# Second expert layer's first chunk sorted by expert, and the first attention's TensorE loop written out

### What does this kernel compute?

```python
h = _L0_tok_ref(x, ...)                                   # patches -> 256
h = h + _L0_attn_ref(_layernorm(h), Wq, Wk, Wv, Wo)       # 16 heads of 64, causal, + its own input
h = h + _L0_ffn_ref(_layernorm(h), ...)                   # 7 experts, top 2, and a shared one
h = h + _L1_attn_ref(_layernorm(h), ...)                  # compressed q/k/v, rope, 16 heads of 16
h = h + _L1_ffn_ref(_layernorm(h), ...)                   # 16 experts, top 4 out of the best 2 of 4 groups

def _L1_ffn_ref(x, router_weight, router_bias, w_gate, w_up, w_down):
    def _route(xf, router_weight, router_bias):
        scores = jax.nn.sigmoid(xf @ router_weight.T)
        s_choice = scores + router_bias
        sg = s_choice.reshape(T, N_GROUP, per_group)
        group_scores = lax.top_k(sg, 2)[0].sum(-1)
        _, gidx = lax.top_k(group_scores, TOPK_GROUP)
        gmask = jnp.zeros((T, N_GROUP), dtype=bool).at[jnp.arange(T)[:, None], gidx].set(True)
        masked = jnp.where(gmask[:, :, None], sg, NEG_INF).reshape(T, E)
        _, topk_idx = lax.top_k(masked, TOP_K)
        w = jnp.take_along_axis(scores, topk_idx, axis=1)
        w = w / (w.sum(-1, keepdims=True) + 1e-20) * ROUTED_SCALE
        return jnp.zeros((T, E), dtype=xf.dtype).at[jnp.arange(T)[:, None], topk_idx].add(w)
    combine = _route(xf, router_weight, router_bias)
    for e in range(E):
        y_e = jax.nn.silu(xf @ w_gate[e].T) * (xf @ w_up[e].T) @ w_down[e].T
        out = out + combine[:, e:e + 1] * y_e
```

### What does the change do?

Chunk 0 of expert layer 1 is sorted by expert where it was sorted by group, so its number of pairs of blocks, its experts for each pair, its row width in DRAM (256 instead of 272), its scatters and gathers and the way its results are combined become those of chunks 1 and 2. The logits of chunk 2, which were put behind pairs 5 and 6 of chunk 0, are put behind its pairs 20 and 21. In attention 0, TensorE's eight tiles are all written out; the other engines keep their loops.

```diff
-OWN_FROM = (5, 14)
+OWN_FROM = (20, 14)
...
-SORTED = (BY_GROUP, BY_EXPERT, BY_EXPERT, BY_GROUP)
+SORTED = (BY_EXPERT, BY_EXPERT, BY_EXPERT, BY_GROUP)
...
-            looped(pe, TILES, body)
+            for t in range(TILES):
+                body(t, last=t == TILES - 1)
```

### Where does the old version spend its time?

How to read it: one execution, slowest core, us unless ns; L and a number is a source line. 1 busy time by engine, 2 the same in 40 slices (tenths; PEclk the granted TensorE clock), 3 DMA queues, 4 the chain that set the end, 5 groups by cost and what they waited for, 6 DMA issues and landing times. The chain is left out here.

```text
span 1699.3 us, 39093 instructions
## 1 busy us (share of the span) xinstructions
PE 1447.7 (85%) x14407; PEld 1260.3 (74%) x14438; DVE 1053.4 (62%) x2238; ACT 760.4 (45%) x1285; POOL 585.1 (34%) x519
## 2 busy tenths in 40 slices
PE   7978989999899986878992886888857999999994
PEld 5867877878778876878882665666647988888894
DVE  5655464465464576666666578777764856655774
ACT  5424444443444443235551665666622334655531
POOL 4025212102112003365354362323303273446664
PEclk9999999999899998989996888989965999999997
DMA  7315635135144005236661010000063234777943
GB/s 268 112 51 175 218 126 176 65 97 184 46 139 162 3 2 198 75 133 205 206 192 53 19 33 1 2 0 0 2 256 127 74 123 143 239 222 241 274 145 109
DMA packets 135637, 207.95 MB, mean 122 GB/s; under 512 B 13744, under 2 KB 106032, under 8 KB 134576
## 3 DMA queue, kind: packets, MB, share of 16 engines
q1 hardware_dynamic: 115168, 154.43, 27.3%
q0 software_dynamic: 17856, 50.55, 9.3%
q10 hardware_dynamic: 2448, 0.61, 0.2%
HBM read 100.75 MB, written 104.79 MB: 121 GB/s over the span
## 5 line engine op out<-in xcount | busy, mean ns | idle before, releaser
L140 PE MATMUL e_p_gu<-e_w_hi,e_xt_hi 128*128 (+1 forms) x708 | 208.9, 295 | 8.0 <-DVE e_xt_lo L719 3.9
L140 PE MATMUL e_p_gu<-e_w_lo,e_xt_hi 128*128 (+1 forms) x708 | 203.1, 287 | 0.0
L140 PE MATMUL e_p_gu<-e_w_hi,e_xt_lo 128*128 (+1 forms) x708 | 203.0, 287 | 0.0
L140 PEld LDWEIGHTS e_p_gu<-e_w_hi,e_xt_hi 128*128 128x128 f32 x708 | 138.3, 195 | 10.0 <-issue 8.5
L1230 POOL DMA_INDIRECT e_xn<-results,e_row_of x104 | 106.5, 1024 | 102.3 <-issue 35.0
L140 PEld LDWEIGHTS e_p_gu<-e_w_lo,e_xt_hi 128*128 128x128 f32 x708 | 138.7, 196 | 0.0
L140 PEld LDWEIGHTS e_p_gu<-e_w_hi,e_xt_lo 128*128 128x128 f32 x708 | 138.4, 195 | 0.0
L1212 POOL DMA_INDIRECT rows<-e_xn,e_row_of x96 | 95.9, 999 | 99.2 <-DVE e_row_of L1453 70.6
L140 PE MATMUL e_p_y<-e_w_hi,e_hid_hi 128*128 (+1 forms) x354 | 116.9, 330 | 7.3 <-DVE e_hid_lo L736 7.0
L140 PE MATMUL a_J<-a_xt_hi,w_qk_hi 128*128 128x512 f32 x256 | 109.0, 426 | 14.3 <-DVE a_xt_lo L1922 12.2
L1904 DVE TENSOR_TENSOR a_ot_lo<-a_O,a_ot_hi 128x1024 fp32r<-128x1024 f32 x32 | 39.2, 1224 | 117.1 <-ACT a_ot_hi L1850 117.1
(11 more groups left out here) (343 smaller groups left out, 4408.3 us busy)
## 6 DMA issues: line engine op xcount, KB each, us to landing
results<-e_y SPq DMA_DIRECT2D x113, 256.0 KB
e_moved<-rows SPq DMA_DIRECT2D x97, 256.0 KB, 3.6
rows<-a_zero SPq DMA_DIRECT2D x22, 1024.0 KB, 5.8
pa_x<-in_x SPq DMA_DIRECT2D x7, 1536.0 KB, 6.2
w_qk_in<-in_we SPq DMA_DIRECT2D x24, 384.0 KB, 6.3
we_parts<-w_qk_in SPq DMA_DIRECT2D x24, 384.0 KB, 2.3
we_parts<-a_e_lo SPq DMA_DIRECT2D x24, 384.0 KB, 2.4
e_w_hi<-we_parts SPq DMA_DIRECT2D x4, 1536.0 KB, 16.8
```

What stands on the lines that cost most here:

```text
L140: mm = eng.matmul(out, lhs[a], rhs[b], start=start and n == 0, stop=stop and n == len(terms) - 1, skip_group_check=skip)
```

### What were the times without the change?

| what | before |
|---|---|
| median of three runs | 1707.77 us (1704.06 to 1709.4) |
| profiled execution, its own time | 1701.42 us |
| its span | 1699.3 us |
| mean granted TensorE clock | 0.922 of full speed |
| PE busy | 1447.7 us (85%), 14407 matmuls |
| DVE busy | 1053.4 us (62%) |
| ACT busy | 760.4 us (45%) |
| POOL busy | 585.1 us (34%) |
| rows scattered, DMAs by POOL (L1212) | 96, 982 ns each |
| results gathered, DMAs by POOL (L1230) | 104, 1024 ns each |

### Did it help?

The kernel now needs 2.1% more time.

The changed kernel takes 1746.74 us (median of 10 runs, 1742.69 to 1749.97), the kernel before 1709.97 us over its own 10 runs: a ratio of 1.0208, 95% interval 1.0184 to 1.0231. It is 37 us slower, where 12 us had been forecast.

A forecast was written before the change was run, and what follows sets the result against it. TensorE was taken to set the pace, except where the second expert layer waits for rows to be scattered. Terms 27 + 3 + 6 - 24 = +12 us gave 1719 us, range 1698 to 1733.

The forecast's parts named there:

- The attention loop: First attention, TensorE: nearly all of 25.6 us idle before a_O, read as loop cost, goes when written out: -24 us.
- The first sorted product: Second expert layer, chunk 0: 16 more scatters cost 20.6 us, routing about 2 us; start at 1325 instead of 1302.
- The saved units turn into waiting: Chunk 0's end: stores held behind SyncE's wait for scatters stop its last pairs; the 16 units saved become waiting.
- The routing of chunk 1: Second expert layer: one piece per unit, about 52 us after chunk 0's start instead of 47, so 1377.
- The other way that was named: Second expert layer: stores do not hold chunk 0, gather 0 is hidden; chunk 1 about 12 us late, kernel 1696 us.
- where chunk 1 had started before: Second expert layer: chunk 1's old start taken as 1432, its new start near 1459, so 27 us later.
- the hold at the end of chunk 1: Second expert layer: 32 gathers instead of 16 stand ahead of chunk 2's 32 scatters, a smaller hold: +6 us.
- The clock behind an idle stretch: Second expert layer, around chunk 1's start: the idle TensorE may restart at the lower clock: +3 us.

### Why the prediction had the side right and the size wrong

Some words for this part. The second expert layer works on its tokens in four chunks; GpSimd (POOL) scatters a chunk's rows to DRAM with one indirect DMA for each block and choice, SyncE loads them back in pairs of blocks, and TensorE computes a unit for each pair and expert. Chunk 0 by group was 10 pairs of 4 units, 40 units; by expert it is 24 pairs of one unit.

What happened: the change made the kernel 37 us slower (1746.74 against 1709.97 us), because chunk 0 of the second expert layer, sorted by expert, puts TensorE behind GpSimd's row scatters. Chunk 0 needs 16 more of them before it can start, and its 24 units no longer cover the routing and the 48 scatters of chunk 1: while those 48 ran, TensorE was busy for 57.9 of 62.4 us before and for 23.8 after, and stood 44.5 us in one stop. Written out alone, the attention loop made the kernel 22 us faster (1688.0 us, ratio 0.9875, interval 0.9832 to 0.9918); the sorting alone made it 60 us slower (1769.55 us, ratio 1.036, interval 1.0301 to 1.0419). The main cause was shown by taking scatters away from the changed kernel: with 24 of chunk 1's 48 left out it took 1714.19 us, 32.6 us less, for 31 us of GpSimd's time; with 16 of chunk 0's 32 left out 1727.47 us, 19.3 us less, for 20.6 us. TensorE's own work fell by 22 us, which became waiting.

Point by point:

- **The attention loop, forecast at -24 us: the size held by luck, the reading behind it did not.** The forecast took all of the 25.6 us that TensorE stood idle in front of the tile a_O, with no releaser, as the price of the loop. Only 15.3 us of it, four stops, lay in the first attention; 10.3 us lay in the second attention and stayed there in the changed kernel. When the four stops went, the wait for a_xt_lo grew from 6.9 to 17.1 us, which VectorE writes from the new tile's rows. Against that four short stops in front of a_S (3.6 us) went too, and the mean granted clock from 160 to 540 us rose from 0.95 to 0.98, which over 380 us is worth some 11 us. Six tiles got 17.5 us shorter in the traces, and the kernel with this part alone 22 us (14 to 29) in the runs.
- **The first sorted product, forecast 23 us later for 16 more scatters at 1.29 us and a little routing: right.** The way from chunk 0's first scatter to its first rows grew by 21.1 us, and leaving 16 scatters out took the wait for the first rows from 26.2 to 5.3 us.
- **The saved units turn into waiting, and the result stores, queued on SyncE behind the load that waits for chunk 1's scatter, hold chunk 0's last pairs: right as a mechanism.** After the change ScalarE waited 46.8 us for a result store and TensorE 44.5 us behind it. The routing of chunk 1, said to take 52 us from the first sorted rows, took 53.5 us (1315.5 to 1369.0). With stores issued ahead of the waiting load the kernel took 1737.1 us, 9.6 us less, so the hold is real but small beside the scatter itself. The layer began 7.4 us earlier than in the trace of before; with that added, chunk 1 started at 1449.0 + 7.4 = 1456 us, where 1459 was forecast.
- **The other way that was named, chunk 1 only 12 us late and 1696 us in all, did not come.** It needed stores that hold nothing; chunk 1 came 34 us late, and even with the stores ahead of the load the kernel took 1737.1 us.
- **The failed step: where chunk 1 had started before.** The forecast took a load at 1429.5 us, followed by a transposition at 1432.5, for chunk 1's first pair. Counting the transposed pairs shows that it was chunk 1's fifth: the first was transposed at 1415.6 and its product started at 1422.2. Counted from the layer's first scatter, the delay of chunk 1 is 26.8 + 7.4 = 34.2 us, not 27 (30 with the clock): the old start had been put 10 us too late, and so the loss came out that much too small.
- **The second failed step: the hold at the end of chunk 1, behind chunk 0's 32 gathers, was sized at +6 us, and the stage from chunk 1's first product to chunk 2's grew by 18.7 us.** TensorE stood 12.4 us for chunk 2's rows, and the low clock behind that cost some 3 us more (8.5 us from the transposition of chunk 2's first pair to its product, 5.0 before). Besides, chunk 2's routing, which advances one piece per unit, had begun only behind chunk 0's 22nd pair: VectorE was still at it, beside the combining of chunk 0, when chunk 3's own rows came up after 15 pairs of chunk 1 (chunk 2's e_row_of was written at 1493.5 us and its weights at 1504.9). The way from the transposition of chunk 1's 15th pair to that of its 18th took 22.3 us (1488.8 to 1511.1), against 14.1 us before (1465.9 to 1480.0). Some 5 us go the other way: the kernel before had lost them at a wait of its own inside this stage (4th to 6th pair of chunk 1 in 11.3 us, 1426.8 to 1438.1, against 6.3 us after). That the combining's fixed pace led to the 12.4 us is shown: with chunk 0 combined from 6 steps behind its end instead of 9, and 1.6 instead of 1.9 steps apart, the wait was gone and the kernel took 1734.14 us, 12.6 us less. The 8 us of crowding was read from the trace and not tested by a run of its own; with chunk 0 combined sooner it stayed (24.5 us for the same way).
- **The clock behind an idle stretch, forecast at +3 us: about right.** From 1390 to 1437 us, with 3.4 us of matmuls in 47 us, the mean granted clock was 0.55 of full speed; in the 10 us after TensorE came back it was 0.63, a mean between its two levels (1.2 and 2.4 GHz), and from 1448 to 1488 us 1.00, the upper one. At 0.63 those 10 us did 6.3 us of work at full clock, a loss of 3.7 us. After the wait for chunk 2's rows it was 0.65 for 11 us.

The terms put together: the sorting was forecast to lose 36 us and lost 51.8 us in the traces of the two kernels. Of the missing 15.8 us, 9.8 are the misplaced old start and 12.7 the mis-sized hold of chunk 2; the new start of chunk 1, 3 us earlier than forecast, the clock's 3 us that it already holds and a last 1 us go the other way. The runs put the sorting alone at 60 us (51 to 72); in its trace the layer grew by 55 us, and the 5 us left are less than the 9 us by which an unchanged stretch differs from one execution to another. The loop's 24 us against 22 leave 2 us of the miss to it: the whole change cost 37 us instead of 12 because the sorting was sized too small.

Two places of the Trainium skill bear on this. "GPSIMD Engine Reference", section Key points, calls GpSimd the only option for indirect DMAs. This kernel keeps to that: all 120 scatters and 120 gathers stand in GpSimd's one queue (104 and 104 before; the 96 scatters of the table of before leave out eight that read from xn). No run here issued them from another engine. "Perfetto Trace Analysis", section What "DMA-bound" means, names the issuing engine's track, solid with DMA slices, as a bound of its own beside that of the DMA engines. The trace agrees: while TensorE waited, up to the last scatter at 1430.4 us, POOL's slices followed each other 1.29 us apart with 0.30 us between them, and from 1390 to 1437 us the DMA engines were busy for 0.32 of the time.

### What carries over to other kernels?

When a change trades matrix work for rows moved by indirect DMAs, add up the issuing engine's queue first: count of DMAs times their spacing, in queue order, and what stands in front of each. Work taken off TensorE is worth something only as long as what is left still covers the next chunk's routing and scatter. And before a delay is read off a trace, make sure which item of the order a row is: here a start taken from the row with a wait in it, instead of by counting pairs, was 10 us off. Stores that share a queue with a load that waits are better issued ahead of it: here that gave 9.6 us.

### What did the runs show that had not been expected?

- A stop of a few microseconds at the head of a tile of TensorE's loop in the first attention (four of 2.8 to 5.2 us, released by nothing that the profile shows) did not come back in any kernel with the tiles written out. The two executions profiled with the loop have it four times each (15.3 and 14.7 us), and its absence was worth more than its length less the new wait: 15.3 us went, and 3.6 us of shorter stops with it, 10.2 us of waiting for a_xt_lo came, and the six tiles still got 17.5 us shorter, with the granted clock up from 0.95 to 0.98. Why TensorE stood there is not shown, nor whether the stops are what had lowered the clock.
- Chunk 1's scatters kept their spacing of 1.29 us in both traces: 61.4 us for 47 gaps before and 61.5 us after (1369.0 to 1430.4), with TensorE idle for most of the second.
- Unchanged stages differ from one execution to another: the first attention's last tile with layer 0's experts, the same in all eight kernels, took 359.8 us in the profiled execution of before, 367.5 us in that of after, and 364.0 to 368.9 us in the other six.
